# Three blocks of short tables looked up by matmul instead of two, ids spread by matmul, and the tower's layers reordered

### What does this kernel compute?

```python
e = jnp.stack([tbl_0[ids[:, 0]], ..., tbl_31[ids[:, 31]]], axis=1)      # [512, 32, 64]
p, q = e[:, ROW_IDX], e[:, COL_IDX]                                      # the 496 pairs of fields
z = jnp.einsum('bne,hne,bnh->bn', p, kernel, q)                          # kernel [64, 496, 64]
h = jnp.concatenate([z, dense_ctx], axis=1)                              # [512, 512]
h = jnp.maximum(h @ W_top1 + b_top1, 0.0)                                # W_top1 [512, 512]
h = jnp.maximum(h @ W_top2 + b_top2, 0.0)                                # W_top2 [512, 256]
y = h @ W_top3                                                           # [512, 1]
```

### What was edited?

Looked up are now three blocks, 0, 2 and 3, and all their six fields have tables of 1000 rows: the fields are put in another order (`FIELD_AT`), and the weights of the pairs with them on the host. Thirteen blocks are gathered. A one-hot instruction now covers both fields of a block, in eight instead of ten steps; the products with the third parts of the tables come last in each block (`STEPS`). The ids are no longer loaded in 128 copies by broadcast DMAs: seven rows of them are loaded and spread by a matmul with ones, which also subtracts each partition's first row. The tables of block 0 are loaded by ScalarE's DMA queue, and the third block is looked up ahead of group 3. In the tower, a quarter of layer one stands ahead of the last two sums, layer two goes by quarters of h1, and the last layer has four matmuls of 128 columns, one to each quarter of the array's columns, for each half of h2.

```diff
-LOOKED_UP = [0, 3]
+
+SHORT = [3, 6, 9, 10, 13, 16]
+LONG = [f for f in range(FIELDS) if f not in SHORT]
+FIELD_AT = SHORT[0:2] + LONG[0:2] + SHORT[2:6] + LONG[2:]
+LOOKED_UP = [0, 2, 3]
 GATHERED = [k for k in range(NK) if k not in LOOKED_UP]
 TP = 125
+ROWS = 8
 PARTS = 3
+
+STEPS = [(r, part) for r in range(ROWS) for part in (0, 1)] + [(r, 2) for r in range(ROWS)]
...
-FILLS = [("block", 1), ("block", 2)]
+FILLS = [("block", 1)]
...
         ids_sb = sb("ids_sb", [P, BT, FIELDS], I32)
+        ids_up_sb = sb("ids_up_sb", [len(SHORT) + 1, BATCH + len(SHORT) * P], I32)
+        ids_up_f = sb("ids_up_f", [len(SHORT) + 1, BATCH + len(SHORT) * P], F32R)
...
+        table = [w1_sb[0:TP, 0:2, :], z_sb[0:TP, 0:2, :], z_sb[0:TP, 2:4, :]]
+        rest = [w1_sb[0:TP, 2:4, :], w2_sb[0:TP, :, :].rearrange("p (i a) n -> p i (a n)", i=2), rest2]
+        one_hot = [prod[0:TP, 0:4, :, :].bitcast(BF16).rearrange("p a b (i n) -> p (a b) i n", i=2),
+                   prod[0:TP, 4:8, :, :].bitcast(BF16).rearrange("p a b (i n) -> p (a b) i n", i=2),
+                   feat[0:TP, NK - ROWS:NK, :].bitcast(BF16).rearrange("p a (i n) -> p a i n", i=2)]
...
-            sp.dma_start(minus_first_row_sb[:], minus_first_row).then_inc(minus_first_row_loaded, 16)
-            sp.dma_start(ids_sb[:], ids.rearrange("(t p) f -> p t f", p=P)).then_inc(ids_loaded, 16)
+            sp.dma_start(ids_up_sb[:], ids_up).then_inc(ids_up_loaded, 16)
+            sp.dma_start(ids_sb[:], ids).then_inc(ids_loaded, 16)
...
                 for i in range(2):
-                    f = 2 * k + i
-                    sp.dma_start(table[n][:, i, 0:rows[f] * EMBED],
-                                 tables[f].rearrange("(p r) e -> p (r e)", p=TP)).then_inc(tables_loaded[n], 16)
-                sp.dma_start(ids_wide[:, 2 * n:2 * n + 2, :], ids_up[:, 2 * n:2 * n + 2, :].broadcast_to(
-                    [P, 2, BATCH])).then_inc(ids_wide_loaded[n], 16)
+                    sp.dma_start(table[n][:, i, :], tables[FIELD_AT[2 * k + i]].rearrange(
+                        "(p r) e -> p (r e)", p=TP)).then_inc(tables_loaded[n], 16)
...
-                sp.wait_ge(ids_short_made, len(rows))
-                sp.wait_ge(f_transposed, LOOKED_UP[1] + 1)
+                sp.wait_ge(f_transposed, LOOKED_UP[-1] + 1)
...
-            for k in LOOKED_UP:
+            for k in LOOKED_UP[1:]:
                 load_tables(k)
             for q in range(NQ):
+                if q == 1:
+                    sp.wait_ge(f_transposed, 1)
                 load_k(q)
...
-            sp.dma_start(out.rearrange("b o -> o b"), y_sb[:]).then_inc(y_stored, 16)
+            sp.dma_start(out.rearrange("(t b) o -> t (b o)", t=BT), y_sb[0:P:32, :]).then_inc(y_stored, 16)
...
-            def shorten_ids(k):
-
-                n = LOOKED_UP.index(k)
...
-                for at in (2 * n, 2 * n + 1):
-                    nc.scalar.activation(ids_short[:, at, :], ids_wide[0:TP, at, :], ACT.Identity,
-                                         bias=minus_first_row_sb[:, at:at + 1]).then_inc(ids_short_made, 1)
...
+            for i in range(2):
+                nc.scalar.dma_start(table[0][:, i, :], tables[FIELD_AT[i]].rearrange(
+                    "(p r) e -> p (r e)", p=TP)).then_inc(tables_loaded[0], 16)
+            for n in range(len(LOOKED_UP)):
+                act.wait_ge(ids_spread, n + 1)
+                nc.scalar.activation(ids_short[:, n, :, :], t_ps[0:TP, n, :, :], ACT.Copy).then_inc(ids_short_made, 1)
...
-            def split_tables(k):
-
-                n = LOOKED_UP.index(k)
+            dve.wait_ge(ids_up_loaded, 16)
+            for part in (slice(0, BATCH + 2 * P), slice(BATCH + 2 * P, BATCH + len(SHORT) * P)):
+                nc.vector.tensor_copy(ids_up_f[:, part], ids_up_sb[:, part]).then_inc(ids_up_made, 1)
+
+            def prepare_look_up(n):
                 dve.wait_ge(tables_loaded[n], 32)
-                for i in range(2):
-                    w = rows[2 * k + i] * EMBED
-                    nc.vector.tensor_tensor(rest[n][:, i, 0:w], table[n][:, i, 0:w], parts[n][0][:, i, 0:w],
-                                            ALU.subtract).then_inc(rest_made, 1)
-                for i in range(2):
-                    w = rows[2 * k + i] * EMBED
-                    dve.wait_ge(rest_made, 2 * n + i + 1)
-                    nc.vector.tensor_tensor(part3[n][:, i, 0:w], rest[n][:, i, 0:w], parts[n][1][:, i, 0:w],
-                                            ALU.subtract).then_inc(part3_made, 1)
-
-            def make_one_hots(k):
-
-                n = LOOKED_UP.index(k)
-                dve.wait_ge(ids_short_made, 2 * (n + 1))
-                for at, (i, r) in enumerate(lookups[k]):
-                    nc.vector.tensor_scalar(one_hot[n][:, at, :], ids_short[:, 2 * n + i, :], float(r), None,
+                nc.vector.tensor_tensor(rest[n][:], table[n], parts[n][0], ALU.subtract).then_inc(rest_made, 1)
+                dve.wait_ge(ids_short_made, n + 1)
+                for r in range(ROWS):
+                    nc.vector.tensor_scalar(one_hot[n][:, r, :, :], ids_short[:, n, :, :], float(r), None,
                                             ALU.is_equal).then_inc(one_hot_made, 1)
+                dve.wait_ge(rest_made, n + 1)
+                nc.vector.tensor_tensor(part3[n][:], rest[n][:], parts[n][1], ALU.subtract).then_inc(part3_made, 1)
 
...
+            def spread_ids():
+                for n in range(len(LOOKED_UP)):
+                    pe.wait_ge(ids_up_made, min(n, 1) + 1)
+                    for i in range(2):
+                        at = BATCH + P * (2 * n + i)
+                        last = nc.tensor.matmul(t_ps[:, n, i, :], ids_up_f[:, at:at + P], ids_up_f[:, 0:BATCH],
+                                                start=True, stop=True)
+                    last.then_inc(ids_spread, 1)
+
...
-                if first == 0:
-                    keep_warm(18 if n == 0 else 5)
-                    pe.wait_ge(part3_made, 2 * (n + 1))
-                for r, part in ((r, part) for r in range(first, end) for part in range(PARTS)):
-                    pair = [at for at, x in enumerate(lookups[k]) if x[1] == r]
+                if first == 0 and n == 2:
+                    pe.wait_ge(f_copied, LOOKED_UP[0] + 1)
+                for at in range(first, end):
+                    r, part = STEPS[at]
                     if part == 0:
-                        pe.wait_ge(one_hot_made, first_lookup[k] + pair[-1] + 1)
-                    for at in pair:
-                        i = lookups[k][at][0]
+                        pe.wait_ge(one_hot_made, ROWS * n + r + 1)
+                    if r == 0 and part == 1:
+                        pe.wait_ge(rest_made, n + 1)
+                    if r == 0 and part == 2:
+                        pe.wait_ge(part3_made, n + 1)
+                    for i in range(2):
                         last = nc.tensor.matmul(
                             fields_at(k)[EMBED * i:EMBED * (i + 1), :],
                             parts[n][part][:, i, EMBED * r:EMBED * (r + 1)],
-                            one_hot[n][:, at, :], start=(r == 0 and part == 0),
-                            stop=(r == rows[2 * k + i] - 1 and part == PARTS - 1),
+                            one_hot[n][:, r, i, :], start=(at == 0), stop=(at == len(STEPS) - 1),
                             tile_position=(0, EMBED * i))
-                if end == max_rows:
+                if end == len(STEPS):
                     last.then_inc(f_transposed, 1)
...
-            look_up_fields(LOOKED_UP[0], 0, max_rows)
+            keep_warm(6)
+            spread_ids()
+            keep_warm(8)
+            look_up_fields(LOOKED_UP[0], 0, len(STEPS))
+            look_up_fields(LOOKED_UP[1], 0, len(STEPS) // 2)
             transpose_fields(1)
-            look_up_fields(LOOKED_UP[1], 0, 7)
-            transpose_fields(2)
-            look_up_fields(LOOKED_UP[1], 7, max_rows)
+            look_up_fields(LOOKED_UP[1], len(STEPS) // 2, len(STEPS))
             for g in range(NG):
+                if g == 3:
+                    look_up_fields(LOOKED_UP[2], 0, len(STEPS))
...
+            def sum_h1(ms, n):
+                pe.wait_ge(z_made, n // 2 + 1)
+                for i in ms:
+                    last = nc.tensor.matmul(h1_at(i), w1_sb[:, n, P * i:P * (i + 1)], z_sb[:, n, :],
+                                            start=(n == 0), stop=(n == NZ - 1))
+                    if n == NZ - 1:
+                        last.then_inc(h1_summed, 1)
+
+            pe.wait_ge(w_loaded, 16 * W_DMAS)
+            pe.wait_ge(p_made, NG - 2)
+            for n in (0, 1):
+                sum_h1((0, 1), n)
             for m in range((NG - 1 - SUM_LAG + 1) // BATCH_G, NG // BATCH_G):
                 sum_batch(m)
-
-
-            pe.wait_ge(w_loaded, 16 * W_DMAS)
-            pe.wait_ge(p_made, NG)
-            for n in range(NZ):
-                pe.wait_ge(z_made, n // 2 + 1)
```

(149 more changed lines are left out.)

5 lines of the change are left out of this document (removed).

### What did one profiled run look like?

How to read it: one execution, slowest core, us unless ns; L and a number is a source line. 1 busy time by engine, 2 the same in 40 slices (tenths; PEclk the granted TensorE clock), 3 DMA queues, 4 the chain that set the end, 5 groups by cost and what they waited for, 6 DMA issues and landing times.

```text
span 240.9 us, 7188 instructions
## 1 busy us (share of the span) xinstructions
PE 221.8 (92%) x3316; PEld 82.1 (34%) x3317; DVE 171.1 (71%) x183; ACT 16.2 (7%) x25; POOL 107.5 (45%) x117
## 2 busy tenths in 40 slices
PE   8159999399999999999999999999999999999894
PEld 3025433133333333333332333333333333334340
DVE  0197458529888898989899898899889899950201
ACT  2023010000000000000000000000000000000210
POOL 4777777777777777777777770000000000000000
PEclk9959999979999999999999999999999999999999
DMA  3994211892323324141423143030200000000000
GB/s 93 276 256 146 70 27 31 251 305 55 112 42 102 83 63 110 33 117 30 114 35 106 35 113 87 8 90 3 90 3 3 3 0 3 3 3 0 0 0 0
DMA packets 9113, 17.48 MB, mean 73 GB/s; under 512 B 3335, under 2 KB 3335, under 8 KB 9084
## 3 DMA queue, kind: packets, MB, share of 16 engines
q1 hardware_dynamic: 5500, 13.35, 18.0%
q0 software_dynamic: 3584, 3.68, 8.5%
HBM read 17.02 MB, written 0.00 MB: 71 GB/s over the span
## 4 chain that ended last, share of the span: by engine, by line
PE 77%; POOL 13%; issue 5%; DMA 3%; DVE 2%; ACT 0%; SPq 0%; DVEq 0%
PE t_ps L399 42%; PE z_ps L416 22%; POOL emb L244 13%; PE t_ps L448 6%; PE t_ps L456 3%; PE t_ps L384 3%; DMA emb<-tbl,ids_sb 2%; DMA ids_sb<-ids 1%; PE z_ps L461 1%; DVE prod L326 1%; DVE z_sb L316 1%; DVE prod L343 0%; DVE prod L340 0%; ACT y_sb L279 0%; SPq L197 0%
## 5 line engine op out<-in xcount | busy, mean ns | idle before, releaser
L326 DVE TENSOR_TENSOR prod<-t_ps,feat 128x1024 f32<-128x1024 f32 x128 | 151.7, 1220 | 33.2 <-PE t_ps L399 32.4
L399 PE MATMUL t_ps<-feat,k_sb 64*32 64x512 f32 x2048 | 126.5, 594 | 0.0
L244 POOL DMA_INDIRECT emb<-tbl,ids_sb x112 | 107.0, 956 | 35.5 <-issue 33.8
L416 PE MATMUL z_ps<-prod,ones_at 64*32 64x512 f32 x1024 | 68.4, 591 | 1.4 <-DVE z_sb L316 0.9
L399 PEld LDWEIGHTS t_ps<-feat,k_sb 64*32 64x32 f32 x2048 | 37.3, 107 | 67.0 <-issue 65.3
L416 PEld LDWEIGHTS z_ps<-prod,ones_at 64*32 64x32 f32 x1024 | 19.5, 108 | 38.2 <-issue 26.8
L254 ACT ACTIVATE feat<-t_ps 128x512 f32<-128x512 f32 x15 | 9.0, 598 | 155.0 <-PE t_ps L384 154.8
L448 PE MATMUL t_ps<-z_sb,w_sb 128*128 128x512 f32 x32 | 14.0, 595 | 0.0
L384 PE MATMUL t_ps<-ident,emb 128*128 128x128 f32 x56 | 9.6, 297 | 4.2 <-DMA emb<-tbl,ids_sb 4.2
L368 PE MATMUL t_ps<-prod 125*64 125x512 bf16 x20 | 4.7, 447 | 8.2 <-DVE prod L309 8.2
L384 PEld LDWEIGHTS t_ps<-ident,emb 128*128 128x128 f32 x56 | 6.2, 146 | 15.2 <-issue 9.2
(11 more groups left out here) (30 smaller groups left out, 42.0 us busy)
## 6 DMA issues: line engine op xcount, KB each, us to landing
k_sb<-k_tiles SPq DMA_DIRECT2D x16, 512.0 KB, 3.8
emb<-tbl,ids_sb POOLq DMA_INDIRECT x112, 3.2
w_sb<-ids_up SPq DMA_DIRECT2D x2, 512.0 KB, 14.0
z_sb<-dense_z SPq DMA_DIRECT2D x4, 256.0 KB, 5.7
w_sb<-w SPq DMA_DIRECT2D x4, 256.0 KB
prod<-tbl SPq DMA_DIRECT2D x2, 312.5 KB
w_sb<-w SPq DMA_DIRECT2D x1, 512.0 KB
z_sb<-tbl SPq DMA_DIRECT2D x1, 312.5 KB
```

Of the source, the lines that this page charges most:

```text
L244: pool.indirect_dma_start(emb[:, n, t, EMBED * i:EMBED * (i + 1)], None, tables[f], bass.IndirectOffsetOnAxis(ap=ids_sb[:, t, f:f + 1], ax ...
L326: nc.vector.tensor_tensor(prod[:, g % P_SLOTS, :, :], t_ps[:, FILL["group", g] % T_SLOTS, :, :], row_fields, ALU.mult).then_inc(p_made, 1)
L399: last = nc.tensor.matmul(t_ps[a:a + 32, FILL["group", g] % T_SLOTS, side, :], k_sb[at, g, a:a + 32], feat[at, col, :], start=True, stop=T ...
L416: last = nc.tensor.matmul(z_ps[a:a + 32, i, :], ones_at[half, 31 - at:63 - at], prod[half, g % P_SLOTS, side, :], start=(at == 0), stop=(a ...
```

### How fast was the old version?

| | us |
|---|---|
| median of 3 runs | 243.64 |
| lowest, highest | 242.74, 244.13 |
| the profiled execution | 242.7 |
| its span | 240.9 |
| TensorE busy | 221.8 (92%) |
| VectorE busy | 171.1 (71%) |
| GpSimd busy | 107.5 (45%) |
| ScalarE busy | 16.2 (7%) |
| longest waits of TensorE: for the one-hots of block 0, for the gather of block 5 | 8.2, 4.2 |

### What was expected?

The prediction took the supply of blocks to bound the kernel ahead of the pair groups and TensorE alone behind them. It summed 243.64 - 9.5 (front) - 3 (tower) = 231.1 us and said 231.2 us, range 227.5 to 235.5 us.

### Faster or slower?

New time over old: 0.9674, so faster.

The changed kernel took 234.99 us (median of 4 runs, 234.31 to 236.87) against 243.19 us for the kernel before on the same chip (242.39 to 244.13). The ratio is 0.9674, with a 95% interval of 0.9604 to 0.9744: 8.2 us faster, inside the forecast range of 227.5 to 235.5 us and 3.8 us above the forecast itself.

A forecast was written before the change was run, and what follows sets the result against it.

The forecast's parts named there:

- TensorE takes 1.3 us a group from block 5 on and never waits long: Pair groups from block 5 on: 1100 matmuls in 60 us, 24 to a group, are 1.3 us a group.
- The tower, the dense layers behind the pairs, gains 3 us: Tower: waits of 0.53 and 0.84 us hidden, some 1.3 us off layer three, cheaper copy of y; 3 us in all.
- TensorE reaches group 10 near 40 us and not 49.8 us: Front: tables land sooner and three groups precede the third lookup, so group 10 comes near 40 us, not 49.8 us.
- Every later block comes 10 us sooner: Gather stream: a gathered block costs 10 us; with block 2 off the queue, every later block comes 10 us sooner.
- the front's 9.5 us: Ahead of the tower: the front's forecast gain, 9.5 us, subtracted from 243.64 us in the sum.
- 48.75 us for the time at which TensorE stops: Kernel before: TensorE was said to stop at 48.75 us for the gather of block 5, the fourth that GpSimd makes.
- Small waits of 1 to 2 us for blocks 6 and 7: After group 10: TensorE waits 1 to 2 us for blocks 6 and 7, using groups faster than gathers come.
- The warning of a slower kernel: Front: tables crowd DMA queues, VectorE runs late, the third lookup's 7 us isn't paid back; 246 us; chance of slower 0.03.

### Why was the prediction right in its range and too high in its gain?

The main cause of the measured outcome is the one forecast: one block of 128-row gathers left GpSimd's stream, and the blocks behind it reached TensorE earlier. With those eight gathers put back, and nothing else changed, the kernel took 246.31 us instead of 234.99 us. That is more than the whole gain of 8.2 us; without the shorter stream the change would have been a loss of 3.1 us (246.31 against 243.17 us).

Step by step:

- *TensorE takes 1.3 us a group from block 5 on and never waits long, so that what the front gains reaches the end.* Right from block 7 on: from its transposes to those of the last block both kernels took 120.4 us. Ahead of it not quite: six groups and a block's transposes take 8.47 us at full clock, but took 9.98 us behind block 5 in the kernel before and 10.05 us behind block 6 in the changed one.
- *The tower, the dense layers behind the pairs, gains 3 us.* Right: from the last block's transposes to the end it took 53.3 us before and 50.5 us after, 2.8 us less. The waits of 0.53 us before the last sums and of 0.84 us before layer two went under matmuls, and the last layer takes 0.40 us twice, half of it hidden, instead of 1.88 us; the store of y gave 0.5 us back.
- *TensorE reaches group 10 near 40 us and not 49.8 us.* Missed by 3 us: it began at 43.16 us. Of that 1.24 us are the wait for block 5, without which its transposes would have begun at 41.3 us; the rest is TensorE's own work ahead of it.
- *Every later block comes 10 us sooner.* This is the term that failed, and with it the front's 9.5 us. The eight gathers less take 10 us off GpSimd's stream, but the stream that they left became 4.7 us later: the last gather of the fourth gathered block was issued at 48.19 us instead of 43.47 us. So the last gather of block 6 was issued 5.3 us sooner and not 10 us (48.19 against 53.44 us). Of the 4.7 us, 2.7 us are the later start: the first gather was issued at 6.20 us instead of 3.47 us, since the ids landed 4.7 us after their issue instead of 2.0 us. They now stand behind the seven rows for the spreading and beside two tables on ScalarE's queue; how much each of these costs is not shown. The other 2.0 us are slower issues while VectorE prepares the lookups: over 0.944 us each they cost 1.1 us in the kernel before and 3.1 us in the changed one, there between 10 and 24 us. With 0.6 us more for landing (5.82 against 5.24 us), the fourth gathered block was transposed 5.3 us later (54.05 against 48.75 us). What the shorter stream gives there is that this block is block 6 and no longer block 5, that is the 9.98 us that TensorE took from one to the other before; 9.98 - 5.3 = 4.7 us is what block 6 came sooner (54.05 against 58.73 us). That this is again near the 10 us of eight gathers is a coincidence: in the kernel before TensorE did not wait for block 6. (The prediction also takes 48.75 us for the time at which TensorE stops; it had stopped 4.25 us before and went on at 48.75 us. The sum does not use it.)
- *Small waits of 1 to 2 us for blocks 6 and 7.* Too small: 1.24 us for block 5, 2.94 us for block 6 and none for block 7. Behind the latter TensorE's granted clock fell to one half (1.2 instead of 2.4 GHz) for some microseconds, and the stretch from block 6 to block 7, 8.47 us before, took 10.05 us. That took 1.6 of the 4.7 us back and left 3.1 us in the profiled execution, the slowest of four; by the medians, and with the tower's 2.8 us taken from the traces, the front kept 8.2 - 2.8 = 5.4 us. The kernel before paid 1.5 us in the same way behind its wait for block 5, and the 4.7 us contain that: the lower clock cost both kernels about the same, and what holds the gain below the forecast is above all the later stream.

What makes the gathers land late at that point is the load of weights and dense inputs. With it moved from 39 us to 97 us, the wait for block 6 was gone, block 8 was transposed at 71.92 instead of 75.15 us, and the kernel took 233.97 us. With it moved to 75 us only, the last gather of block 6 landed in 2.34 us instead of 5.82 us, but that of block 9 took 8.18 us, block 9 came at 86.17 us as in the changed kernel (86.19 us), and the time was 236.99 us. Even with the ids loaded first and the load moved to 75 us, where TensorE waited 0.26 us in all for blocks 5 to 7, block 7 came at 59.45 us, 7.8 us sooner than in the kernel before (67.20 us): the front's 9.5 us were not reached there either. The Trainium skill, page "DMA: Bandwidth & Descriptors", section "SWDGE vs HWDGE vs iDMA", says that inside each DMA engine the queues of GpSimd and of the other engines are different ones and are served in turn; that agrees with a gather of 128 rows that waits among bulk packets of others, 2.5 us on quiet engines and 5.2 to 8.2 us beside the load.

The warning of a slower kernel, that the third lookup would not be paid for, names what did not happen: the lookups ended at 31.77 us, with three groups already done, where the groups began at 31.92 us before.

Two things stay open. The 2.7 us of later start were only partly undone: with the ids loaded first the gathers still began at 4.82 us, and no version held the tables of block 0 back. And the executions of one kernel scatter by up to 4 us (234.58 to 238.60 us), apparently with the landing of block 6's last gather: two traces of the same kernel have its wait at 2.94 and 4.59 us, and differ by 1.8 us in block 7 and in the span; with the load at 97 us, where block 6 isn't waited for, the four executions lie within 1.3 us.

### What carries over to other kernels?

When work is taken off a serial stream, look at what the same change does to that stream's start and to each of its steps: here eight gathers of 1.25 us were taken off, and 5.3 us were lost to a later first element, slower issues and a later landing. A bulk load that nobody waits for can still delay the small transfers that everybody waits for; put it where the consumer has the most slack, and look at the next transfer behind its new place, since moving it from 39 to 75 us only moved the wait. And after a wait is shortened, ask which wait comes next in the same stream before adding the gain to the sum.

### What did the runs show of the hardware that was not expected?

The issue of an indirect DMA is not a constant. It took 0.94 us through most of the kernel, but 1.08 to 1.97 us for the nine that began between 10 and 24 us. GpSimd's timeline of the changed kernel there:

```profile
12.94 1.09 POOL L257 DMA_INDIRECT emb<-tbl,ids_sb  x1 [0.30 <-issue]
14.34 1.97 POOL L257 DMA_INDIRECT emb<-tbl,ids_sb  x1 [0.30 <-issue]
16.62 1.09 POOL L257 DMA_INDIRECT emb<-tbl,ids_sb  x1 [0.30 <-issue]
18.01 1.09 POOL L257 DMA_INDIRECT emb<-tbl,ids_sb  x1 [0.30 <-issue]
19.40 1.97 POOL L257 DMA_INDIRECT emb<-tbl,ids_sb  x1 [0.30 <-issue]
...
24.46 0.94 POOL L257 DMA_INDIRECT emb<-tbl,ids_sb  x1 [0.30 <-issue]
```

VectorE's timeline of the same time:

```profile
13.14 1.22 DVE L309 TENSOR_TENSOR part<-w_sb 125x1024 bf16<-125x1024 f32 x1
14.28 1.21 DVE L303 TENSOR_TENSOR w_sb<-z_sb 125x1024 f32<-125x1024 f32 x1
15.41 2.87 DVE L306 TENSOR_SCALAR prod<-ids_short 125x1024 bf16<-125x1024 int16 x8
```

Both issues of 1.97 us began while the subtraction of a table's upper half ran (14.28 and 19.34 us) and ended 0.9 us into the one-hots behind it. In a second trace of this kernel and in those of its five variants the pair stands at 14.1 to 14.5 and 19.1 to 19.5 us with 1.96 or 1.97 us, each time less than 0.1 us behind the start of that subtraction, and once VectorE reads PSUM instead (from 24.9 us) no issue takes more than 0.95 us. The first slow issue says more: in the seven traces it began between 9.71 and 10.18 us, during the subtraction for the first table, and took 1.12 to 1.50 us, and whenever it began, it ended 0.9 us behind the start of the one-hots. So its end was tied to VectorE's instructions and not to its own start. The Trainium skill, page "SBUF — State Buffer", section "Who interferes with whom", says that a VectorE instruction with two inputs in SBUF contends with a GpSimd instruction that reads SBUF. The traces agree with that, as the subtraction has two inputs in SBUF and the issue of a gather reads its ids there; no run here took VectorE's work away to show it outright. In sum the nine issues cost 3.1 us over nine of 0.944 us.

A gather of 32 KB took 2.5 us to land on quiet engines and up to 8.18 us beside 2.5 MB of other loads. The granted clock stayed full behind TensorE's waits for a gather of 2.09 and 2.82 us and was at half during or behind those of 2.94, 3.63, 4.25, 4.59, 5.50 and 7.50 us.
